# A depthwise convolution as eight tap projections on TensorE, or as shifted taps on VectorE and ScalarE

**Profile.** How to read it: one execution, slowest core, us unless ns; L and a number is a source line. 1 busy time by engine, 2 the same in 40 slices (tenths; PEclk the granted TensorE clock), 3 DMA queues, 4 the chain that set the end, 5 groups by cost and what they waited for, 6 DMA issues and landing times.

```text
span 981.8 us, 16156 instructions
## 1 busy us (share of the span) xinstructions
PE 731.7 (75%) x5993; PEld 284.0 (29%) x5993; DVE 774.1 (79%) x1195; ACT 500.5 (51%) x1062; POOL 313.1 (32%) x300
## 2 busy tenths in 40 slices
PE   0777888889999989999888999846654655654553
PEld 0443333333233332333235454311111211211112
DVE  7487887898998989998406356579999899899963
ACT  1522566677787878889773554623322323232210
POOL 9101211110110010010023100049875677676640
PEclk9955889999998999999799999957777767677765
DMA  4350222002000000000000000000000000000000
GB/s 107 70 120 7 61 40 65 3 2 34 2 2 2 2 2 2 1 2 2 2 2 1 1 1 1 0 0 1 1 1 1 0 12 0 1 12 0 1 11 12
DMA packets 19603, 14.35 MB, mean 15 GB/s; under 512 B 3855, under 2 KB 19396, under 8 KB 19524
## 3 DMA queue, kind: packets, MB, share of 16 engines
q1 hardware_dynamic: 19524, 13.31, 6.2%
HBM read 8.91 MB, written 4.19 MB: 13 GB/s over the span
## 4 chain that ended last, share of the span: by engine, by line
PE 44%; DVE 40%; ACT 8%; issue 5%; POOL 1%; DMA 0%; SPq 0%; POOLq 0%; DVEq 0%; ACTq 0%
DVE maxcol L1336 18%; PE bank L715 9%; PE bank L894 8%; DVE arena_v L1552 6%; PE bank L697 5%; DVE arena_v L1488 4%; PE bank L678 3%; PE bank L919 3%; ACT bank L1175 2%; DVE xn L1232 2%; ACT probs L1095 2%; DVE nrm L1232 2%; PE bank L813 1%; DVE x L1255 1%; DVE stats L1220 1%
## 5 line engine op out<-in xcount | busy, mean ns | idle before, releaser
L1336 DVE TENSOR_REDUCE maxcol<-bank 128x2 f32<-128x1024 f32 (+3 forms) x320 | 322.7, 1058 | 47.7 <-PE bank L684 26.4
L1095 ACT ACTIVATE probs<-bank 128x512 f32<-128x512 f32 (+3 forms) x640 | 300.3, 535 | 87.6 <-PE bank L697 81.4
L894 PE MATMUL bank<-arena_k,sel 32*128 32x512 f32 x512 | 107.6, 898 | 124.3 <-DVE arena_v L1488 123.7
L715 PE MATMUL bank<-probs,arena_v 128*32 128x256 f32 (+3 forms) x2560 | 190.5, 377 | 0.5 <-POOL probs L509 0.5
L509 POOL TENSOR_SCALAR_AFFINE_SELECT probs<-probs 128x256 f32<-128x256 f32 x128 | 52.1, 407 | 425.4 <-ACT probs L1095 425.1
L1175 ACT ACTIVATE bank<-bank,neg_ag 128x512 f32<-128x512 f32 x128 | 79.3, 658 | 201.9 <-PE bank L894 201.9
L533 POOL TENSOR_TENSOR arena_v<-arena_v,c_rep 128x1024 f32<-128x1024 f32 x64 | 150.6, 2354 | 55.0 <-DVE arena_v L1552 55.0
L1552 DVE TENSOR_TENSOR_SCAN arena_v<-bank,carry,arena_v 128x512 f32<-128x512 f32 x128 | 156.7, 1265 | 0.0
L697 PE MATMUL bank<-arena_q,arena_k 51*128 51x512 bf16 (+3 forms) x640 | 132.6, 368 | 7.6 <-ACT probs L1095 7.5
L678 PE MATMUL bank<-arena_k,arena_q 48*128 48x512 bf16 (+3 forms) x640 | 122.7, 369 | 16.9 <-DVE maxcol L1336 13.5
L524 POOL TENSOR_SCALAR arena_v<-arena_v 128x1024 f32<-128x1024 f32 x64 | 66.9, 1045 | 114.8 <-DVE arena_v L1488 110.6
(11 more groups left out here) (206 smaller groups left out, 728.0 us busy)
## 6 DMA issues: line engine op xcount, KB each, us to landing
split_parts<-parts SPq DMA_DIRECT2D x8, 384.0 KB, 3.4
arena_q<-split_parts SPq DMA_DIRECT2D x48, 64.0 KB
arena_k<-split_parts SPq DMA_DIRECT2D x48, 64.0 KB
x<-in_L_attn_x SPq DMA_DIRECT2D x4, 256.0 KB, 3.2
arena_q<-maxT SPq DMA_DIRECT2D x64, 3.0 KB
out_x<-x SPq DMA_DIRECT2D x4, 256.0 KB, 2.3
probs<-in_L_ffn_w_fc SPq DMA_DIRECT2D x1, 256.0 KB
probs<-in_L_ffn_w_proj SPq DMA_DIRECT2D x1, 256.0 KB
```

The costliest lines, as they stand in the source:

```text
L715: ins = mm(pv_ps[32 * n:32 * n + 32, lo:hi], vaug[:, j, 4 * quad + n, :], probs[:, s % 3, n, lo:hi], start=(j == 0 and part == 0), stop=(j ...
L894: return mm(dst, sel[rows, sub, :], src[rows, hf, CW * c:CW * (c + 1)], start=True, stop=True, tile_position=(32 * blk, 0))
L1095: f(probs[:, s_ % 3, n, q0:CW], st_bank[(4 * s_ + n) % 3][:, q0:CW], ACT.Exp, scale=DK ** -0.5).then_inc(exp_done, 1)
L1336: v.tensor_reduce(maxcol[:, w_ % 2, i, 2 * m:2 * m + 2, g], job_banks("piece", gp)[:, :, 0:w], AX.X, ALU.max).then_inc(scores_max, 1)
```

**Old kernel.**

| | before |
|---|---|
| median of 3 runs | 983.35 us (980.79 to 985.22) |
| the profiled execution | 983.37 us, its span 981.8 us |
| TensorE matmul busy | 731.7 us (75%) |
| VectorE busy | 774.1 us (79%) |
| ScalarE busy | 500.5 us (51%) |
| GpSimd busy | 313.1 us (32%) |
| chain of work that ended last | PE 44%, DVE 40%, ACT 8%, issue 5% |
| middle stage, 500 to 640 us: PE, DVE, ACT busy | 122.49, 70.52, 71.56 us of 140 |

**Computes.**

```python
x = x + _layernorm(_L0_ffn_ref(_layernorm(x, axis=-1), ...), axis=-1)
x = x + _layernorm(_L1_attn_ref(_layernorm(x, axis=-1), ...), axis=-1)

def _mamba_forward(x, W_in, conv_w, conv_b, W_x, W_dt, b_dt, A_log, D_param, W_out):
    xz = jnp.einsum('bld,ed->ble', x, W_in)                 # 128 -> 512
    x_path, z_path = jnp.split(xz, 2, axis=-1)              # 256 and 256
    xc = jnp.transpose(x_path, (0, 2, 1))
    xc = jax.lax.conv_general_dilated(xc, conv_w, window_strides=(1,), padding=[(D_CONV - 1, 0)],
             dimension_numbers=('NCH', 'OIH', 'NCH'), feature_group_count=D_INNER)   # 4 taps for each channel
    xc = _silu(jnp.transpose(xc, (0, 2, 1)) + conv_b)
    x_dbl = jnp.einsum('bld,ed->ble', xc, W_x)
    # dt, B and C from x_dbl; softplus; the scan over time; the gate silu(z_path); the output projection
```

**Patch.** The four taps of each half become one projection (`xpT`), whose rows ScalarE copies from PSUM to `xp` (with four columns kept from the chunk before), and a second time, scaled with the last tap's weight, to `taps`. VectorE adds the three other taps, each a multiply-add of 512 columns for each half. The silu reads `taps`. The transpose and the projection of chunk k-2 move ahead of "up" of the round (in round 2: behind "up", ahead of "down"), and the gate's projection becomes a function of its own at the old place. The preparation scales and transposes no tap weights.

```diff
-        w_tap = probs[:, 2, 0:2, :].rearrange(...)
-        tapT = sb("tapT", [P, CONV, DI])
+        xpT = sb("xpT", [P, DI])
+        xp = sb("xp", [P, 2, 4 + CW])
+        oT = xp[:, :, 4:]
+        taps = ring[:, 11:13, :]
...
             def in_projection(c):
                 pe.wait_ge(xT_done[2], c + 1)
-                t0 = 4 + CW * c - (CONV - 1)
                 for hf in range(HALVES):
                     if c:
                         pe.wait_ge(sp_a_done, 2 * (c - 1) + hf + 1)
-                    for k in range(CONV):
-                        ins = mm(bank[4 + hf], tapT[:, k, P * hf:P * (hf + 1)], xT[:, t0 + k:t0 + k + CW],
-                                 start=(k == 0), stop=(k == CONV - 1))
-                    ins.then_inc(pre_ps, 1)
+                    mm(bank[4 + hf], xpT[:, P * hf:P * (hf + 1)], xTc[c], start=True, stop=True).then_inc(pre_ps, 1)
+
+            def gate_projection(c):
...
             for k in range(ROUNDS):                                   # TensorE
+                if in_round(k, 2) and k > 2:
+                    mamba_transpose(k - 2)
+                    in_projection(k - 2)
                 if in_round(k, 0):
                     up(k)
+                if k == 2:
+                    mamba_transpose(0)
+                    in_projection(0)
...
                 if in_round(k, 1):
                     down(k - 1)
                 if in_round(k, 2):
-                    mamba_transpose(k - 2)
-                    in_projection(k - 2)
+                    gate_projection(k - 2)
                     x_projection(k - 2)
...
+            def take_x_path(c):                                       # ScalarE
+                if c:
+                    act.wait_ge(x_kept, c)
+                for hf in range(HALVES):
+                    act.wait_ge(pre_ps, 4 * c + hf + 1)
+                    f(xp[:, hf, 4:], bank[4 + hf], ACT.Copy).then_inc(xp_done, 1)
+                for hf in range(HALVES):
+                    if c:
+                        act.wait_ge(silu_done, 4 * (c - 1) + hf + 1)
+                    f(taps[:, hf, :], bank[4 + hf], ACT.Copy,
+                      scale=conv_w[:, hf, CONV - 1:CONV]).then_inc(xp_done, 1)
+
             for k in range(ROUNDS):
+                if in_round(k, 2) and k > 2:
+                    take_xT(2, k - 2, bank[0])
+                    take_x_path(k - 2)
                 if in_round(k, 0):
                     take_xT(1, k, bank[0])
...
-                if in_round(k, 2):
-                    take_xT(2, k - 2, bank[0])
+                if k == 2:
+                    take_xT(2, 0, bank[0])
+                    take_x_path(0)
...
                     for hf in range(HALVES):
-                        act.wait_ge(pre_ps, 4 * c + hf + 1)
-                        f(xc[:, hf, t], bank[4 + hf], ACT.Silu, bias=conv_b[:, hf:hf + 1]).then_inc(silu_done, 1)
+                        act.wait_ge(tap_done, 6 * c + 5 + hf)
+                        f(xc[:, hf, t], taps[:, hf, :], ACT.Silu, bias=conv_b[:, hf:hf + 1]).then_inc(silu_done, 1)
...
+            def convolve(c):                                          # VectorE
+                for k in range(CONV - 1):
+                    for hf in range(HALVES):
+                        if k == 0:
+                            dve.wait_ge(xp_done, 4 * c + 3 + hf)
+                        else:
+                            dve.wait_ge(tap_done, 6 * c + 2 * (k - 1) + hf + 1)
+                        v.scalar_tensor_tensor(taps[:, hf, :], xp[:, hf, 1 + k:1 + k + CW], conv_w[:, hf, k:k + 1],
+                                               taps[:, hf, :], ALU.mult, ALU.add).then_inc(tap_done, 1)
+                dve.wait_ge(tap_done, 6 * (c + 1))
+                v.tensor_copy(xp[:, :, 0:4], xp[:, :, CW:]).then_inc(x_kept, 1)
+                dve.wait_ge(x_kept, c + 1)
...
+                if in_round(k, 2):
+                    convolve(k - 2)
                 if in_round(k, 3):
                     bound_input(k - 3)
                 if in_round(k, 1):
                     dve.wait_ge(pj_ps, k)
                     ln_stats(3, k - 1, ps_tile(bank[3]))
```

More of the change, by code:

```diff
@@ L95, in build @@
         maxT = sb("maxT", [12, 2, CW], BF16)
-        oT = sb("oT", [P, 2, CW])
+        xp = sb("xp", [P, 2, 4 + CW])
+        oT = xp[:, :, 4:]
         resid = oT
@@ L164, in build @@
         q1 = probs[0:RANK, 1, 2, D:2 * D]
-        w_tap = probs[:, 2, 0:2, :].rearrange("p a t -> p (a t)").rearrange("p (k h e) -> p k h e", k=CONV, h=HALVES)
-        tapT = sb("tapT", [P, CONV, DI])
+        xpT = sb("xpT", [P, DI])
         zT = sb("zT", [P, DI])
@@ L223, in build @@
         N_WEIGHTS = 22
-        PREP_SLOTS = 11
+        PREP_SLOTS = 10
         consts = sem("consts")
@@ L248, in build @@
         fc_ps, relu_done, relu2_done, pj_ps = sem("fc_ps"), sem("relu_done"), sem("relu2_done"), sem("pj_ps")
+        xp_done, tap_done, x_kept = sem("xp_done"), sem("tap_done"), sem("x_kept")
         pre_ps, silu_done = sem("pre_ps"), sem("silu_done")
@@ L607, in _ @@
             qkv(2)
[L608 to L616, removed]
+            b4 = slot(4)
+            for hf in range(HALVES):
+                ins = tr(b4[:, P * hf:P * (hf + 1)], w_in[:, hf, :], ident[:, :])
+            ins.then_inc(prep_pe, 1)
             qkv(3)
-            b6 = slot(6)
+            b6 = slot(5)
             pe.wait_ge(prep_dve, 2)
@@ L622, in _ @@
             ins.then_inc(prep_pe, 1)
-            b7 = slot(7)
+            b7 = slot(6)
             mm(b7[0:RANK, 0:D], fbT[:, :], w_v[:, :], start=True, stop=True)
@@ L626, in _ @@
                skip_group_check=True).then_inc(prep_pe, 1)
-            b8 = slot(8)
-            pe.wait_ge(prep_act, 8)
+            b8 = slot(7)
+            pe.wait_ge(prep_act, 7)
             mm(b8[0:UDIM, 0:D], luT[:, :], r1[:, :], start=True, stop=True).then_inc(prep_pe, 1)
-            b9 = slot(9)
+            b9 = slot(8)
             pe.wait_ge(prep_dve, 3)
@@ L637, in _ @@
             ins.then_inc(prep_pe, 1)
-            b10 = slot(10)
-            pe.wait_ge(prep_act, 9)
+            b10 = slot(9)
+            pe.wait_ge(prep_act, 8)
             mm(b10[:, 0:D], w_l[:, :], ident[:, :], start=True, stop=False)
@@ L785, in up @@
                 if c >= 3:
-                    pe.wait_ge(xT_done[2], c - 2)
+                    pe.wait_ge(xT_done[2], c - 1)
                 transposed_chunk(1, c, xn, bank[0])
@@ L824, in mamba_transpose @@
                 pe.wait_ge(xn_done[2], c + 1)
-                pe.wait_ge(xT_done[1], min(c + 3, CHUNKS))
+                pe.wait_ge(xT_done[1], max(3, min(c + 2, CHUNKS)))
                 transposed_chunk(2, c, attn, bank[0])
@@ L1042, in _ @@
             middle_parts(1)
-            for g in range(2):
-                act.wait_ge(prep_pe, 5 + g)
-                took(f(tapT[:, 2 * g:2 * g + 2, :].rearrange("p k d -> p (k d)"), prep_bank(4 + g), ACT.Copy))
+            act.wait_ge(prep_pe, 5)
+            took(f(xpT[:, :], prep_bank(4)[:, 0:DI], ACT.Copy))
             take_qkv(3)
+            act.wait_ge(prep_pe, 6)
+            took(f(pjT[:, :, :].rearrange("p m e -> p (m e)"), prep_bank(5), ACT.Copy))
             act.wait_ge(prep_pe, 7)
-            took(f(pjT[:, :, :].rearrange("p m e -> p (m e)"), prep_bank(6), ACT.Copy))
+            f(q1[:, :], prep_bank(6)[0:RANK, 0:D], ACT.Copy, scale=gate[0:RANK, 0:1])
+            took(f(r1[:, :], prep_bank(6)[0:LR, P:2 * P], ACT.Copy))
             act.wait_ge(prep_pe, 8)
[L1050 to L1053, removed]
+            took(f(r2[:, :], prep_bank(7)[0:UDIM, 0:D], ACT.Copy))
             middle_parts(2)
             middle_parts(3)
+            act.wait_ge(prep_pe, 9)
+            took(f(fcT[:, :], prep_bank(8), ACT.Copy))
             act.wait_ge(prep_pe, 10)
-            took(f(fcT[:, :], prep_bank(9), ACT.Copy))
-            act.wait_ge(prep_pe, 11)
-            took(f(wlT[:, :], prep_bank(10)[:, 0:D], ACT.Copy))
+            took(f(wlT[:, :], prep_bank(9)[:, 0:D], ACT.Copy))
             def take_max(u):
@@ L1287, in _ @@
             dve.wait_ge(weights_in, 16 * N_WEIGHTS)
[L1288 to L1291, removed]
+            v.memset(xp[:, :, 0:4], 0.0).then_inc(prep_dve, 1)
             low_parts(1)
@@ L1396, in _ @@
             take_heads(UNITS - 1)
+            def convolve(c):
+                for k in range(CONV - 1):
+                    for hf in range(HALVES):
+                        if k == 0:
[7 more added lines that the diff above has]
+                dve.wait_ge(x_kept, c + 1)
             def largest_b(c):
```

**Effect.** The edit cost 3.0% of the run time.

The changed kernel takes 1013.26 us (median of 4 runs, 1009.72 to 1013.89) against 982.39 us before: a ratio of 1.0304 (95% interval 1.0269 to 1.0339), 30.9 us slower. The change took tap matmuls off TensorE, and the kernel got slower by more than their whole price of 28.5 us.

The account below looks back on a forecast made before the run. TensorE looked like the middle stage's limit, but a second chain of nearly equal length ran beside the taps. Losses of 18.5 us less about 2 gave 983 + 16 = 999 us; overlap made it 997, range 983 to 1008.

Parts of the forecast that it names:

- the places: Middle stage, round 2: projection ahead of "down", whose end moves from 536.2 to 543.2 us; next projection 8 us late.
- VectorE's multiply-adds: Middle stage, each chunk: six at about 0.68 us; in round 2 they end near 545, norms begin 8.9 us later.
- TensorE's 21 us of relief: Middle stage: tap matmuls fall from 28.5 us to a quarter; removal alone could win only some 3 us in round 2.
- Rounds 2 to 5: Middle stage: losses of 8, 2.5, 4.5 and 3.5 us by round, together 18.5 us.
- matmuls that ran at a lowered clock near 610 us: Middle stage, TensorE: about 2 us taken off the 18.5 us loss.
- The lighter preparation: Preparation: worth nothing, since the ternary weights hold VectorE there.
- The other side: Taps hide in VectorE's idle time, TensorE keeps a higher clock into scan; half of 21 us won, 972 us; faster 0.13.

**Why the prediction was right in direction and wrong in size.**

The forecast was slower, 997 us with a range of 983 to 1008; measured were 1013.26 us, 30.9 us above before and not 14.

- **The main cause.** In each round the transposed copy, the new projection and ScalarE's copies were put ahead of the feed-forward "up" and "down". "Down" opens the chain of two layer norms, the silu table load and the silus, for which the next projection waits; what stands ahead of "down" delays all of it. With only these places changed, and the taps still on TensorE, the kernel took 1020.94 us against 980.89, 40 us slower with no work added. With the taps on VectorE and ScalarE but the old places, it took 993.96 us, 13.1 us above its before: 17.8 of the 30.9 us are the places, the other 13.1 us come with the moved work, the lowered clock behind its idle time included. The prediction named the places as the cause, and that held.
- **VectorE's multiply-adds.** The prediction put six at 0.68 us and the norms of round 2 at 545.1 us; measured were 4.08 us for six and 545.97 us. Counted from the first "up", the norms came 10.5 us later than before, where 8.9 were priced; 1.5 us of that is the new projection at a lowered clock. Kept on VectorE in the best place tried, taps and copies left the kernel 13 us slower than before (ratio 1.0105).
- **Removed matmuls win little.** The prediction called TensorE's 21 us of relief nearly worthless, as the chain of "down", norms, table load and silus beside the tap matmuls is almost as long. The runs bear it out: with the old places TensorE stood idle for up to 7.6 us in the hole that they left.
- **Rounds 2 to 5.** Priced for the new places and the moved work were 8, 2.5, 4.5 and 3.5 us, 18.5 in all, and nothing for the way from the last projection to the scan stage. The steps from the first "up" to the projection behind the silus of round 2, from there to that of each next round, and from the last to the scan stage grew by 9.4, 7.1, 7.4, 4.2 and 2.4 us. Without the time that matmuls lost at a lowered clock (next point) it is 7.8, 2.5, 4.7, 2.0 and 0 us, 17 in all: apart from the clock the sum was close. The step to round 3 is typical: the work from the projection behind the silus to the end of its group took 12.45 us in place of 9.5, and "up" 5.40 in place of 3.80, both at a lowered clock; what is left, 2.5 us, is the price that was given. Luck had a part in round 4: its 4.5 us were put on the projection and the copies ahead of "down", but the norms also waited 2.3 us behind the end of "down" (613.84 to 616.13 us) for the multiply-adds and the bound's products on VectorE.
- **The step that failed: TensorE's clock.** The prediction took 2 us off, "for matmuls that ran at a lowered clock near 610 us", and did not ask what the new idle stretches do. They were 9.2, 7.4, 6.9 and 6.0 us long; the granted clock was 0.50 (1.2 GHz) behind them, and behind the first three a group of four matmul records that took 1.93 us took 3.7. So a term of some 13 us to be added was put as 2 us to be taken off. Summed over the slow matmul groups on the chain of waits that is 15.2 us (6.1 for the projection behind the silus, 2.5 for the next, 1.5 for the new projection of round 2, 1.6 for "up" of round 3, 1.9 for the gate in round 5, 1.6 for the last group), where before it was 1.7 us: net 13.5 us of the 30.6 us that the stage grew. Of the 15.2 us, 10.5 stand behind the four long idle stretches; the new projection of round 2 stands behind one of 3.7 us. "Up" of round 3 stands behind gaps of under 2 us and the last group behind narrow matmuls, and why the clock was low there is open. Useless matmuls put into the idle time brought the projection behind the silus back to 1.93 us in all four rounds and the stage from 165.0 to 157.2 us (the whole from 1013.26 to 1007.88 us by medians, with intervals that overlap): about half of the 15.2 us is shown by a run, and in one profiled execution of each kernel; the rest is only read from durations.
- **The lighter preparation** was priced at nothing. The first "up" begins at 509.14 instead of 509.93 us, but at 510.88 us in another kernel with the old preparation and at 510.83 us in one with the lighter one: no gain is to be seen.
- **The other side** (taps hidden, higher clock into the scan stage, 972 us) did not come: the granted clock of the middle stage fell from 0.95 to 0.83, and the scan stage stayed at 337.5 us.

The Trainium skill, "TensorE: Matmul & The Clock Gate", section "HAM oscillation — how this bites in real kernels", describes a kernel in which each wait between groups of matmuls makes the next group start at half rate. The middle stage after is such a case: 3.68, 3.67 and 3.67 us for one group of projections in three rounds running, 1.93 us where the wait was filled.

**What to carry to other kernels.**

An engine that is busy 85% of a stage need not be what the stage waits for: follow the chain that starts at each round's first release, and see whether the work to be removed runs beside it or in it. When work moves, price separately what it costs and what now stands behind it; here the places cost 17.8 us and the work 13.1. And where a change leaves TensorE idle for 6 to 9 us a round, as here, the first one or two groups behind the gap have to be priced at half the clock, from rows at that level (3.7 us for a group of 1.93 us). Filling the gap gave back less than those rows add up to: 7.8 us of the stage.

**What was not expected of the hardware.**

- The clock can fall while the profile counts TensorE as fully busy. Window of the kernel before:

```profile
608.00:612.00 4.00, 4.00 (x19) 2.60 (x19) 1.73 (x6) 1.13 (x2) 0.00 (x0) 0.72 0.01 2
```

  What ran ahead was a group of sixteen matmul records of only 16 columns (1.96 us), and the four records of 512 columns behind it took 3.63 us in place of 1.96. It happened in one round of four before, and in two of four in the kernel with old places and fillers (3.56 and 3.76 us), which is part of why its fillers brought less than reckoned. The changed kernel had it in round 5 (3.56 us). That the narrow matmuls are the reason was not tested.
- Filling idle time in the middle stage did not carry over: the granted clock of the scan stage was 0.66 with it and 0.68 without in the changed kernel, and 0.67 both with and without it in the kernel with the old places.
- In round 3 the multiply-adds and the copy of eight columns ran beside GpSimd's squares, and they were slower. VectorE's timeline, after:

```profile
572.89 4.85 DVE L1421 SCALAR_TENSOR_TENSOR arena_v<-xp,conv_w,arena_v 128x512 f32<-128x512 f32 x6 [2.11 <-ACT arena_v L1119]
577.77 1.02 DVE L1424 COPY xp<-xp 128x8 f32<-128x8 f32 x1
```

  GpSimd's, after:

```profile
576.01 1.18 POOL L520 TENSOR_TENSOR probs<-probs 128x512 f32<-128x512 f32 x1 [40.58 <-ACT probs L1134]
577.72 1.04 POOL L520 TENSOR_TENSOR probs<-probs 128x512 f32<-128x512 f32 x1 [0.53 <-ACT probs L1134]
```

  The copy took 1.02 us instead of 0.17 and the six multiply-adds 4.85 instead of 4.07, all of it in one of them:

```profile
L1421 DVE SCALAR_TENSOR_TENSOR arena_v<-xp,conv_w,arena_v x24: 743/746/1527, 541.7 to 645.4; 128x512 f32<-128x512 f32 x24
```

  Its figures are the least, the median and the most in ns. The slow one is the sixth of round 3, from 576.2 us, and GpSimd's first operation began at 576.01. The Trainium skill, "SBUF — State Buffer", section "Who interferes with whom", says that a VectorE operation with two SBUF inputs and a GpSimd operation that reads SBUF exclude each other on a shared port for the whole instruction; the multiply-add has two such inputs, and its 1.53 us in place of 0.74 agree in kind: a wait to the end of GpSimd's operation (577.19 us) would have made it about 1.7 us, an estimate from these rows. The copy has one input only; it begins 0.05 us behind a GpSimd operation of 1.04 us and ends with it, which looks the same, but its cause is not shown. Here it cost nothing, as VectorE then waited for "down" until 583.87 us.
